# Four of eight images move from unrolled code into a loop on every engine

## The edit

The bodies of images 2 to 5 are no longer written out. Each engine makes one body, with the image number in a register, and runs it four times; images 0, 1, 6 and 7 stay as they were. The counts of the waits in that body and the places of the image in DRAM are then expressions of the register. `eng.Fori(start, end)` runs from start up to end - 1, with a compare and branch at the end of the body on that engine alone; there is no barrier in it.

```diff
             prologue()
             body(0, True, False)
-            for b in range(1, NB - 1):
+            body(1, True, True)
+            with eng.Fori(2, NB - 2) as b:
                 body(b, True, True)
+            body(NB - 2, True, True)
             body(NB - 1, False, True)
             tail()
```

## The computation

```python
def _L0_conv_ref(x, w_qkv, w_o):
    ...
    attn = jnp.einsum('bhqd,bhkd->bhqk', q, k) * scale
    attn = jax.nn.softmax(attn, axis=-1)
    out = jnp.einsum('bhqk,bhkd->bhqd', attn, v)
    ...
    out = out @ w_o
...
def _L1_conv_ref(x, w1, b1, w2, b2, bias_w, bias_b):
    ...
    bias = x @ bias_w.T + bias_b
    xb = x.reshape(B, H, W, nb, bs)
    xf = jnp.fft.rfftn(xb, axes=(1, 2), norm='ortho')
    ...
    out = jnp.fft.irfftn(xc, s=(H, W), axes=(1, 2), norm='ortho')
    out = out.reshape(B, H, W, C)
    return out + bias
...
x = x + _L0_conv_ref(_gn(x), L0_conv_w_qkv, L0_conv_w_o)
x = x + _L1_conv_ref(_gn(x), L1_conv_w1, L1_conv_b1, L1_conv_w2, L1_conv_b2, L1_conv_bias_w, L1_conv_bias_b)
```

## Baseline

| what | value |
|---|---|
| time, median of 3 (lowest to highest) | 1551.08 us (1544.21 to 1557.58) |
| the profiled execution: time | 1544.21 us |
| the profiled execution: span | 1542.2 us |
| instructions in the span | 24621 |
| PE busy | 1473.1 us, 96% |
| DVE busy | 1220.5 us, 79% |
| ACT busy | 1003.8 us, 65% |
| POOL busy | 166.7 us, 11% |
| chain that ended last | PE 74%, DVE 17%, issue 3%, DMA queue of SyncE 2% |

### Profiler output for the unedited kernel

The page is one execution under the profiler, slowest core; times in us unless marked ns, Lnnn a source line. Parts: engine busy times, 40 slices in busy tenths (PEclk is TensorE's granted clock), DMA queues, the critical chain, the costliest instruction groups (busy, mean ns, idle before and its releaser), DMA issues.

```text
span 1542.2 us, 24621 instructions
## 1 busy us (share of the span) xinstructions
PE 1473.1 (96%) x8768; PEld 682.2 (44%) x8768; DVE 1220.5 (79%) x2175; ACT 1003.8 (65%) x1945; POOL 166.7 (11%) x257
## 2 busy tenths in 40 slices
PE   7799999999999999999999999999999999999887
PEld 5333344444444454444544454444544444434454
DVE  4898879987799868988699878988699877897131
ACT  2167766767667676767767766677767776777511
POOL 2000001200003000120013000030012100030000
PEclk9699999999999999999999999999999999999998
DMA  5410233143252232342351431431431432311213
GB/s 126 82 42 20 33 50 72 29 74 61 44 111 43 51 72 66 68 70 53 63 111 22 73 71 30 104 62 39 84 70 28 67 70 44 91 29 31 56 36 85
DMA packets 93852, 93.71 MB, mean 61 GB/s; under 512 B 23201, under 2 KB 75170, under 8 KB 93730
## 3 DMA queue, kind: packets, MB, share of 16 engines
q1 hardware_dynamic: 93730, 92.14, 30.8%
HBM read 14.23 MB, written 6.29 MB: 13 GB/s over the span
## 4 chain that ended last, share of the span: by engine, by line
PE 74%; DVE 17%; issue 3%; SPq 2%; DMA 1%; ACT 1%; POOL 0%; DVEq 0%; POOLq 0%
PE o_acc L1247 20%; PE ring L1226 13%; PE scores L1194 13%; DVE row_max L984 13%; PE ring L1270 6%; PE ring L1316 4%; PE ring L1370 2%; PE ring L1383 2%; PE ring L1283 2%; PE ring L1376 2%; DVE xt L1035 2%; PE ring L1292 1%; PE ring L1362 1%; PE ring L1389 1%; DVE stats L1023 1%
## 5 line engine op out<-in xcount | busy, mean ns | idle before, releaser
L984 DVE TENSOR_REDUCE row_max<-ring 128x1 f32<-128x512 f32 x1536 | 970.6, 681 | 147.5 <-PE ring L1226 145.6
L887 ACT ACTIVATE probs<-scores 128x512 f32<-128x512 f32 x1536 | 828.6, 598 | 288.8 <-PE scores L1194 282.6
L1226 PE MATMUL ring<-k_stack,q_stack 48*128 48x512 f32 x1536 | 572.6, 457 | 21.3 <-DVE row_max L984 18.1
L1194 PE MATMUL scores<-q_stack,k_stack 50*128 50x512 f32 x1536 | 573.0, 453 | 2.4 <-ACT probs L887 1.4
L1247 PE MATMUL o_acc<-probs,v_aug 128*18 128x512 f32 x3072 | 405.4, 600 | 2.3 <-ACT probs L887 1.2
L1194 PEld LDWEIGHTS scores<-q_stack,k_stack 50*128 50x128 f32 x1536 | 236.7, 185 | 293.6 <-ACT probs L887 265.1
L1226 PEld LDWEIGHTS ring<-k_stack,q_stack 48*128 48x128 f32 x1536 | 239.3, 187 | 150.6 <-DVE row_max L984 81.6
L543 POOL TENSOR_TENSOR inv_all<-o_raw,inv_all 128x1024 f32<-128x1024 f32 x23 | 54.2, 2356 | 626.2 <-DVE inv_all L1011 626.2
L1247 PEld LDWEIGHTS o_acc<-probs,v_aug 128*18 128x18 f32 x3072 | 51.6, 96 | 127.8 <-issue 87.3
L1316 PE MATMUL ring<-xt,w_qk 96*128 96x256 f32 x336 | 91.8, 399 | 2.2 <-DVE row_max L984 2.1
L1316 PEld LDWEIGHTS ring<-xt,w_qk 96*128 96x128 f32 x336 | 57.6, 189 | 33.9 <-DVE row_max L984 26.9
(11 more groups left out here) (163 smaller groups left out, 1046.2 us busy)
## 6 DMA issues: line engine op xcount, KB each, us to landing
q_stack<-qk_parts SPq DMA_DIRECT2D x288, 64.0 KB, 3.3
k_stack<-qk_parts SPq DMA_DIRECT2D x144, 128.0 KB, 4.3
rows_b<-rows_a SPq DMA_DIRECT2D x128, 96.0 KB, 2.9
spec_b<-spec_a SPq DMA_DIRECT2D x64, 102.0 KB, 2.4
x_in<-in_x_dram SPq DMA_DIRECT2D x8, 768.0 KB, 6.8
x_res<-in_x_dram SPq DMA_DIRECT2D x8, 768.0 KB, 6.7
o_t<-inv_all SPq DMA_DIRECT2D x96, 64.0 KB, 2.3
rows_b<-spec_b SPq DMA_DIRECT2D x32, 192.0 KB, 3.3
```

The costliest lines, as they stand in the source:

```text
L887: nc.scalar.activation(probs[:, GH * (s % 2) + h, :], scores[:, n % SCORE_BANKS, :], ACT.Exp, scale=SCALE).then_inc(probs_made, 1)
L984: nc.vector.tensor_reduce(row_max[:, which, m:m + 1], max_bank(g, unit, i), AX.X, ALU.max).then_inc(max_taken, 1)
L1194: mm(scores[:, n % SCORE_BANKS, :], k_stack[rows, 2 * g + hp, P * kt:P * (kt + 1)], q_stack[rows, g, half, hp, :], start=True, stop=True). ...
L1226: mm(max_bank(g, unit, i), q_stack[rows, g, half, hp, P * qt:P * (qt + 1)], k_stack[rows, 2 * g + hp, HALF * which:HALF * (which + 1)], st ...
```

## A guess before measuring

The prediction took TensorE to bound the looped stretch, with no work removed and control work added: 1551 + 13 us for handovers + 9 us for jumps = 1573 us, range 1549 to 1632.

## On the chip

The kernel now needs 1.0% more time.

The changed kernel takes 1567.85 us (median of 6 runs, 1566.85 to 1571.49), the kernel before 1553.47 us beside it (6 runs, 1544.21 to 1557.58). The ratio is 1.0102, 95% interval 1.0072 to 1.0132: slower by about 14.4 us by the medians and 15.8 us by the ratio (11 to 21 by its interval).

A forecast was written before the change was run, and what follows sets the result against it.

The forecast's parts named there:

- PE bounds the stretch: Where the loops run, per 190 us stretch: TensorE is the limit, busy 187 to 188 us, DVE about 158, ACT about 134.
- 256 handovers at 0.05 us each, 13 us, for the register-valued waits: Weight loads held up by ACT or DVE, half taken to fall in looped images: register-valued waits add 13 us.
- each jump costs a small transfer's landing, 2.9 us, 9 us for three: At each engine's three jumps back: code must be fetched again, priced at 2.9 us each, 9 us in all.
- The way to the other side: Registers worked out while engines wait, jumps within the maxima's 11-step lead: time stays about 1551 us or a little below.
- The worse case: In four looped images: register-valued waits hold PE's sequencer, over 400 per image at 0.05 us, 80 us, about 1630 us.

## Afterwards

### Why the prediction was right about the time and wrong about one of its two terms

The forecast was 1573 us with 1549 to 1632; the kernel takes 1567.85 us. The direction was right and the forecast loss of 22 us against the measured 14.4 us has the right size, but by luck: the sum is made of one term of 13 us that measured about 2 at most, and one of 9 us that was too small.

The main cause of the outcome: TensorE's loop has to jump back three times, and each time its sequencer waits 3.6 to 4.2 us for code; its queue of matmuls runs dry, PE stands for 3.0 to 3.6 us, and it goes on at half clock for 3.4 us or longer. The four looped images took 15.2 us more in the profile: 8.1 us of that is PE standing at the jumps, and about 6.6 us, an estimate from the clock's windows, is the half clock behind them. Looping TensorE alone costs 1.0109 of the kernel before (1.0052 to 1.0166), looping all the others and not TensorE 0.9996 (0.9965 to 1.0028), and the changed kernel with nothing more than a hint that tells TensorE's sequencer of the jump in advance comes from 1.0102 to 1.0029, with a branch of 0.34 us.

- Step "PE bounds the stretch": held. In a window without a jump PE was busy 188.27 of 190 us, as before, and whatever PE stood still was lost. ACT and DVE alone stood 2.4 and 2.8 us at each of their jumps where only TensorE was written out, and the time stayed the same.
- Step "256 handovers at 0.05 us each, 13 us, for the register-valued waits": this failed. No row gave the 0.05 us. With all the register work but SyncE's, and no jump, the ratio was 0.9986 (0.9961 to 1.0012), so at most 1.9 us were lost by the interval, and 2.3 us in its one profile. In the changed kernel the weight loads waited for ACT as long as before (265.2 against 265.1 us). Nearly all register work was thus hidden while the engines were busy; the register addition at the end of a trip took 32 ns on TensorE, a matmul of the loop's score tiles about 450. The handovers that looked tight were not: in the kernel before the weight loads of the score tiles waited 265.1 us for ACT, but the matmuls of these tiles only 2.4 us in all, so the loads waited while earlier matmuls were still running.
- Step "each jump costs a small transfer's landing, 2.9 us, 9 us for three": right in kind and in the idle time (8.1 us more than before), too small as a term. It left out that the clock falls behind such a gap. The 15.2 us of the four images come to 5 us per jump where 2.9 had been taken; in one execution with TensorE alone looped the half clock lasted some 17 us behind two of the jumps, and the four images lost 24.3 us.
- The way to the other side, jumps hidden by the 11 steps by which the row maxima run ahead: it nearly held for four engines and failed for TensorE. With TensorE written out the others' jumps made it wait 1.4 us in all. But the lead is one of finished maxima, and TensorE is the engine that makes them, so it has no lead over itself; what it had queued lasted 0.9 us.
- The worse case, waits that hold TensorE's sequencer for 80 us: did not occur: the kernel with all the register work and no jump took 1551.5 us.

TensorE was not the only engine that waited for code at its jumps. ACT and DVE waited about as long for code, behind a branch of 45 or 63 ns, and with the hint on TensorE alone PE waited 2.7 us for ACT behind the three jumps. That is the larger part of the 0.29% that stayed, by one profile. What is left open is whether telling ACT of its jump would bring it back, and why the clock stayed at half for 3.4 us behind some jumps and for 17 us behind others.

### What to carry to other kernels

The price of a loop is paid at the jump of the engine that is the bottleneck, not in its body: counts held in registers cost about 2 us in 1551 here, too little for the timed runs to tell, even with over 400 waits per image on TensorE. So leave the bottleneck's engine written out and loop the others, or tell its sequencer of the jump in advance, and look at each engine's jumps before anything else: at the duration of COMPARE_BRANCH and at the time from it to the engine's next instruction, since on ACT and DVE the whole wait stood there. When the bottleneck's jump is mended, the next engine's jump can show, as ACT's did. A stall of TensorE of about 3 us is to be priced with the half clock behind it, which here added 6.6 us to 8.1 us of standing in one execution, and more in another.

### What the runs showed of the hardware that was not expected

Code reaches the engines by two queues, and which engine it is for can be read from the experiments: with TensorE alone looped the page counts 82 packets on q8 and 53 on q14 (70 and 52 before), with the others alone looped 70 and 80. So q8 carries TensorE's code and q14 that of the others; by the megabytes on the page a packet is about 16 KB on q8 and 8 KB on q14.

```profile
q8 instruction: 82, 1.34, 0.4%
q14 instruction: 53, 0.43, 0.1%
```

```profile
q8 instruction: 70, 1.15, 0.3%
q14 instruction: 80, 0.66, 0.1%
```

These are the lines of the kernel with TensorE alone looped and of the one with the other four looped. The second one fetches 28 packets more on q14 than the kernel before, and yet its time is the same: ACT and DVE stand 2.4 to 2.8 us at each jump, but TensorE has work queued and waits for them only 1.4 us in all.

Where a wait for code is seen differs by engine. On TensorE it lies inside the branch (3.60 to 4.17 us), on ACT and DVE behind a branch of 45 or 63 ns, before the first instruction of the next trip (3.0 and 3.6 us in the kernel with only TensorE written out). GpSimd and SyncE went on within 0.2 and 0.4 us.
